# Cross attention with a mixture of experts: the late rows' ids product and two turns placed earlier in TensorE's order

## The chip, the cores and the metric

The kernel runs on one core of a Trainium2 chip. The metric is the device time of one execution in microseconds (us), and lower is better. The core has five engines with instruction streams of their own: TensorE (PE in the profile, its weight loads PEld), VectorE (DVE), ScalarE (ACT), GpSimd (POOL) and SyncE (SP). They meet only at semaphores. Sixteen DMA engines serve all the queues; here the queue of SP (q1 in the profile) carries the loads and the queue of GpSimd (q0) the indirect gathers and scatters.

## The reference, cut to what matters

```python
x = x + xattn(layernorm(x), ctx, ctx, Wq, bq, Wk, bk, Wv, bv, Wo, bo)   # 16 x 128 rows of 256, 16 heads
x1 = layernorm(x)
expert_id = argmax(x1 @ wr + br, -1)                # one of 8 experts for each of the 2048 rows
h = gelu(x1 @ w1[e] + b1[e])                        # 256 -> 1024
y = h @ w2[e] + b2[e]                               # 1024 -> 256
out = x + y[of the row's own expert]
```

Everything is float32. Only the chosen expert's product is needed for a row, so the kernel sorts the rows by expert and computes each row once.

## The kernel before

The first part (to about 160 us) does the attention, one block of 128 rows after the other (`NB` = 16 blocks). For each block it also writes a record (the row and its normalised form) to DRAM and computes the row's eight logits.

The second part works on 18 slots of up to 128 rows. A slot holds rows of one expert (F), or two halves or four quarters of different experts (H, Q). The first three slots (`EARLY` = 3) are filled from the first ten blocks of rows; their ids are known before the attention ends. The other fifteen are the late slots, 3 to 17. Their ids come out of a chain: the last logits, one-hot rows and ranks on VectorE (`choose`, `find_late_places`), then a product on TensorE (`name_late_tokens`, 64 small matmuls, L1255) that turns places into row ids, then VectorE's `take_ids` (L961, L963), which makes the index list, then GpSimd's `gather(3)` to `gather(7)` (L486) one after the other. Each gather fetches 128 rows of 2 KB from the records by an indirect DMA.

For a slot s TensorE does these steps:

- `turn_xe(s)` (L1316): waits for the slot's gather, then two transposes of the gathered rows into a bank of PSUM, `V_BANK`. VectorE copies them out (`take_xe`, L1012; for slots 0 to 2 ScalarE does it). A turn waits until the copy of the turn before it is made.
- `up(s)` (L1334): 32 matmul instructions, rows by the first matrix of the expert, into `H_BANK[s % 2]`; before it TensorE waits for the matrix (1 MB, loaded by SP, L317) and for the copy. ScalarE then applies bias and gelu in two halves, each released by a semaphore after 16 instructions. Split slots use `up_split` and `turn_h`.
- `down(s)` (L1376, L1373): reads the slot's expert number into a register of TensorE, waits for the gelu, 16 instructions by the second matrix, which is in SBUF already. VectorE's `finish(s)` (L1054) adds the residual, and GpSimd's `scatter(s)` (L480) writes the rows out.

SP's loads of first matrices, `load_up_weights(n)`, go into five buffers. Loads 3 and 4 (for slots 3 and 4) are issued as soon as VectorE has named the whole late slots; load 5 and those behind it (split slot 5 takes loads 5 and 6) wait for the naming of the split slots (`name_split_slots`, its last line L957); load n from 5 on also waits until `up` of the slot that used the buffer is done. A load takes about 1.2 us of SP's time, because SP reads the expert's number from SBUF first.

All orders are written out by hand. In TensorE's order the place of the change is the stretch between `count_ranks(1)`, which gives VectorE the ranks, and the loop over the late slots. In that loop, for slot s, TensorE does `up(s + 1)`, `turn_xe(s + 2)`, `down(s)`.

Of the kernel before, what the change touches and what calls it, by code (L numbers as in the profile page):

```python
# [14 lines left out]
def cross_attention_moe_kernel(nc, x, ctxT, wqT, bqT, wkT, bkT, wvT, bv, woT, bo, wr, br, w1, b1T, w2, b2, out):  # L15
# [4 lines left out]
    HD = D // HEADS  # L20
    HG = P // HD
    E, _, F = w1.shape
    FC = F // P
    NTOK = NB * S
# [32 lines left out]
    with ExitStack() as ctx:  # L57
# [169 lines left out]
        def blocks(s):  # L227
            slot = ORDER[s]
            if slot < FULL:
                return [(slot, 0, P)]  # L230
            if slot < FULL + HALVED:
                return [(FULL + 2 * (slot - FULL) + j, P // 2 * j, P // 2 * (j + 1)) for j in range(2)]
            return [(FULL + 2 * HALVED + 4 * (slot - FULL - HALVED) + j, UNIT * j, UNIT * (j + 1)) for j in range(4)]

        def split(s):
            return ORDER[s] >= FULL
# [459 lines left out]
        def _(dve):  # L696
# [309 lines left out]
            with nc.vector.register("dve_0") as r0, nc.vector.register("dve_1") as r1, \  # L1006
# [3 lines left out]
                def take_xe(s):  # L1010
                    dve.wait_ge(sm["xeT_ready"], s + 1)
                    v.tensor_copy(xeT[:, s % 2], V_BANK[:, 0:D].rearrange("p (c s) -> p c s", c=KC))\  # L1012
                        .then_inc(sm["xeT_taken"], 1)

                def experts(s):
                    for j, (t, _, _) in enumerate(blocks(s)):
                        v.reg_load(regs[j], slot_e_i[0:1, t:t + 1])
                    return [nc.s_assert_within(v.snap(regs[j]), 0, E - 1) for j in range(len(blocks(s)))]
# [24 lines left out]
                def add_b2(s, es):  # L1043
                    dve.wait_ge(gathered_in[s], 16)
                    for e, (_, lo, hi) in zip(es, blocks(s)):
                        ins = v.tensor_tensor(gathered[lo:hi, s % GATHERED, 0:D], gathered[lo:hi, s % GATHERED, 0:D], b2_sb[lo:hi, bass.ds(e * D, D)], ALU.add)
                    ins.then_inc(sm["b2_done"], 1)

                def finish(s):
                    dve.wait_ge(sm["b2_done"], s + 1)  # L1050
                    dve.wait_ge(sm["ye_ready"], s + 1)
                    if s >= Y_RING:
                        dve.wait_ge(y_out[s % Y_RING], s // Y_RING * 16)
                    v.tensor_tensor(y_sb[:, s % Y_RING], gathered[:, s % GATHERED, 0:D], Y_BANK[s % 2][:, 0:D], ALU.add)\  # L1054
                        .then_inc(sm["ye_done"], 1)
# [15 lines left out]
                take_xe(3)  # L1071
                es = experts(3)
                add_b2(3, es)
                finish(2)
                take_xe(4)
                for s in range(EARLY, SLOTS):
                    if split(s):
                        add_b1(s, es)
# [14 lines left out]
        def _(pe):  # L1093
# [116 lines left out]
            def project_o(b):  # L1210
                pe.wait_ge(sm["o_done"], b + 1)
                for c in range(KC):
                    ins = t.matmul(U_BANK[:, 0:D], oT[:, c], wo_sb[:, c], start=(c == 0), stop=(c == KC - 1))  # L1213
                ins.then_inc(sm["y_ready"], 1)
# [33 lines left out]
            def name_late_tokens(bank):  # L1248
                pe.wait_ge(sm["rank_taken"], 2)
                pe.wait_ge(sm["place_hot_dve"], 3)  # L1250
                pe.wait_ge(sm["place_hot_pool"], NB - FIRST)
                pe.wait_ge(sm["chosen_done"], 2)
                for b in range(NB):
                    for q in range(UNITS):
                        ins = t.matmul(bank[UNIT * q:UNIT * (q + 1), 0:LATE], low_token[:, b], unit_hot[:, b, :, q],  # L1255
                                       start=(b == 0), stop=(b == NB - 1))
                ins.then_inc(sm["ids_ready"], 1)
# [50 lines left out]
            def turn_xe(s):  # L1308
                pe.wait_ge(gathered_in[s], 16)
                if s == 0:  # L1310
                    pe.wait_ge(sm["v_taken"], NB)
                    pe.wait_ge(sm["ids_taken"], 1)
                if s > 0:
                    pe.wait_ge(sm["xeT_taken"], s)
                for c in range(KC):
                    ins = t.transpose(V_BANK[:, P * c:P * (c + 1)], gathered[:, s % GATHERED, D + P * c:D + P * (c + 1)], ident[:])  # L1316
                ins.then_inc(sm["xeT_ready"], 1)

            def up_ready(s):
                for n in range(first_load[s], first_load[s + 1]):  # L1320
                    pe.wait_ge(w1_in[n % W1_BUFFERS], (n // W1_BUFFERS + 1) * 16)
                pe.wait_ge(sm["xeT_taken"], s + 1)
                if s >= 2:
                    pe.wait_ge(sm["gelu_done"], (s - 1) * 2)

            def up(s, first=0, last=FC):
                if first == 0:
                    up_ready(s)
                    if s == 1:
                        pe.wait_ge(sm["x1_done"], NB)  # L1330
                        pe.wait_ge(sm["logits_taken"], NB - 1)
                for f in range(first, last):
                    for c in range(KC):
                        ins = t.matmul(H_BANK[s % 2][f // 4][:, P * (f % 4):P * (f % 4 + 1)],  # L1334
                                       w1_buf[first_load[s] % W1_BUFFERS][:, c, P * f:P * (f + 1)], xeT[:, s % 2, c],
                                       start=(c == 0), stop=(c == KC - 1))
                    if f % 4 == 3:
                        ins.then_inc(sm["hT_ready"], 1)
# [19 lines left out]
            def down(s, reg):  # L1358
                if split(s):
                    used = [len(blocks(i)) // 2 for i in staging if i <= s]  # L1360
                    pe.wait_ge(sm["w2_copied_act"], sum(used))
                    pe.wait_ge(sm["w2_copied_dve"], sum(used))
                else:
                    t.reg_load(reg, slot_e_i[0:1, ORDER[s]:ORDER[s] + 1])
                    e = nc.s_assert_within(t.snap(reg), 0, E - 1)
                if s >= 2:
                    pe.wait_ge(sm["ye_done"], s - 1)
                for c in range(FC):
                    if c % 4 == 0:
                        pe.wait_ge(sm["gelu_done"], s * 2 + (c // 4 + 1))  # L1370
                    if split(s):
                        for i, (_, lo, hi) in zip(staging[s], blocks(s)):
                            ins = t.matmul(Y_BANK[s % 2][lo:hi, 0:D], hT[:, s % 2, c, lo:hi], w2_block[i][:, c * D:(c + 1) * D],  # L1373
                                           start=(c == 0), stop=(c == FC - 1))
                    else:
                        ins = t.matmul(Y_BANK[s % 2][:, 0:D], hT[:, s % 2, c], w2_flat[:, bass.ds(e * (FC * D) + c * D, D)],  # L1376
                                       start=(c == 0), stop=(c == FC - 1))
                ins.then_inc(sm["ye_ready"], 1)

            with nc.tensor.register("slot_expert_0") as reg0, nc.tensor.register("slot_expert_1") as reg1:  # L1380
                pe.wait_ge(sm["w2_in"], 16 * E)
                pe.wait_ge(sm["slots_done"], 1)
                turn_xe(0)
                turn_xe(1)
                up(0, 0, 4)
                project_o(NB - 1)
                route(NB - 3)
                turn_x1(NB - 2)
                up(0, 4, 8)
                route(NB - 2)  # L1390
                up(1, 0, 2)
                turn_x1(NB - 1)
                up(1, 2, 4)
                route(NB - 1)
                up(1, 4, 8)
                pe.wait_ge(sm["logits_taken"], NB)
                count_ranks(1, RANKS[1])
                turn_xe(2)
                down(0, reg0)
                up(2)  # L1400
                name_late_tokens(IDS[1])
                down(1, reg1)
                pe.wait_ge(sm["slots_done"], 3)
                down(2, reg0)
                turn_xe(3)
                up(3)
                turn_xe(4)
                for s in range(EARLY, SLOTS):
                    if split(s):
                        turn_h(s)  # L1410
                    if s + 1 < SLOTS:
                        if split(s + 1):
                            up_split(s + 1)
                        else:
                            up(s + 1)
                    if s + 2 < SLOTS:
                        turn_xe(s + 2)
                    down(s, (reg0, reg1)[s % 2])
# [29 lines left out]
```

## Time and profile before

| | before |
|---|---|
| time, median of 3 runs | 310.12 us (309.46 to 310.27) |
| the profiled execution: its time | 309.63 us |
| its span, first to last instruction | 307.8 us |
| mean granted clock of TensorE | 0.996 |
| busy: TensorE, VectorE, GpSimd, ScalarE | 93%, 58%, 48%, 45% of the span |
| TensorE's share of the chain of work that ended last | 75% |
| DMA: SP's queue, GpSimd's queue | 46.9%, 6.7% of 16 engines |

The profiled execution has 1.8 us outside its span. Busy shares are averages over the whole span: the second part is what the change is about, and there the timeline has to be read, not the average. In the profile L12 is line 12 of the kernel; a timeline row gives start, duration, engine, line, operation, output and inputs, and how long the engine sat idle before it and what released it.

### The profile page before, as it was taken

The numbers are of one execution on the slowest core, as the hardware profiler recorded it, in microseconds if no ns is written. First come the engines' busy times: TensorE is split into PE (matmuls) and PEld (weight loads), VectorE is DVE, ScalarE is ACT, GpSimd is POOL, SyncE is SP. The second block draws the span as 40 slices with busy tenths as digits, with TensorE's granted clock in tenths as the row PEclk, the third lists the DMA queues.
The fourth block names the chain that finished last, engine by engine and source line by source line (L and its number), as shares of the span: only waits on it lengthen the run. The fifth ranks groups of instructions, "written<-read, shape, count | busy, mean of one in ns | idle before, by whom it ended". The sixth has DMA issues, their size and how long they took to land.

```text
span 307.8 us, 8460 instructions
## 1 busy us (share of the span) xinstructions
PE 285.9 (93%) x3019; PEld 218.3 (71%) x3019; DVE 179.0 (58%) x417; ACT 138.3 (45%) x299; POOL 149.1 (48%) x402
## 2 busy tenths in 40 slices
PE   6799999999999999987789989999999999999990
PEld 6687788787778877865688878558588554484970
DVE  2647787787877888888748311463361355551900
ACT  2555666555565566652452216044544144435230
POOL 5888667777776665686544571222222211111111
PEclk9999999999999999999999999999999999999998
DMA  6994554544450100146215999688599677874000
GB/s 168 324 346 145 175 165 123 164 133 147 137 167 36 37 36 36 36 175 222 86 57 174 332 405 399 241 293 269 200 392 352 222 272 279 293 290 155 2 21 17
DMA packets 29962, 57.88 MB, mean 188 GB/s; under 512 B 2909, under 2 KB 18399, under 8 KB 29792
## 3 DMA queue, kind: packets, MB, share of 16 engines
q1 hardware_dynamic: 26624, 50.34, 46.9%
q0 software_dynamic: 2304, 6.82, 6.7%
q8 instruction: 25, 0.41, 0.5%
q10 hardware_dynamic: 992, 0.17, 0.5%
q14 instruction: 17, 0.14, 0.1%
HBM read 51.04 MB, written 6.55 MB: 187 GB/s over the span
## 4 chain that ended last, share of the span: by engine, by line
PE 75%; DVE 11%; DMA 5%; POOL 4%; issue 3%; SPq 1%; POOLq 0%; DVEq 0%
PE scores_all L1373 9%; PE scores_all L1376 9%; PE bank L1334 7%; PE scores_all L1346 6%; PE scores_all L1185 5%; PE bank L1206 5%; PE scores_all L1103 5%; DVE shared L750 4%; PE bank L1213 4%; PE bank L1122 4%; PE bank L1146 4%; PE scores_all L1334 4%; PE bank L1346 3%; DMA inputs<-records,gather_i 2%; DVE peaks L742 2%
## 5 line engine op out<-in xcount | busy, mean ns | idle before, releaser
L480 POOL DMA_INDIRECT out<-y_sb,scatter_i x18 | 18.2, 1014 | 93.7 <-DVE y_sb L1054 92.8
L1376 PE MATMUL scores_all<-w_sb,hT 128*128 x160 | 36.3, 381 | 1.0 <-issue 1.0
L742 DVE TENSOR_REDUCE peaks<-scores_all 128x16 f32<-128x2048 f32 x16 | 36.7, 2291 | 0.2
L570 ACT ACTIVATE shared<-scores_all 128x2048 f32<-128x2048 f32 x16 | 30.0, 1878 | 14.6 <-PE scores_all L1185 14.6
L1376 PEld LDWEIGHTS scores_all<-w_sb,hT 128*128 128x128 f32 x160 | 29.7, 190 | 5.4 <-issue 1.8
L552 ACT ACTIVATE shared<-bank,bk_pair,own 128x128 f32<-128x128 f32 x64 | 24.1, 457 | 14.0 <-PE bank L1146 14.0
L627 ACT ACTIVATE hT<-hT 128x512 f32<-128x512 f32 x16 | 10.1, 630 | 43.7 <-DVE hT L1032 43.4
L1054 DVE TENSOR_TENSOR y_sb<-inputs,scores_all 128x256 f32<-128x256 f32 x18 | 7.6, 420 | 30.8 <-issue 23.4
L486 POOL DMA_INDIRECT inputs<-records,gather_i x18 | 17.8, 992 | 10.3 <-issue 4.9
L1185 PEld LDWEIGHTS scores_all<-shared 32*128 32x128 f32 x512 | 15.9, 186 | 8.1 <-DVE shared L750 8.1
L1185 PE MATMUL scores_all<-shared 32*128 32x128 f32 x512 | 19.0, 284 | 2.1 <-DVE shared L750 0.6
L605 ACT ACTIVATE hT<-bank,b_sb 128x128 f32<-128x128 f32 x48 | 13.5, 373 | 14.2 <-PE bank L1334 13.1
L1103 PE MATMUL scores_all<-shared 32*128 32x256 f32 x256 | 18.3, 400 | 1.4 <-ACT shared L584 1.3
L1334 PE MATMUL bank<-xeT,shared 128*128 128x128 f32 x160 | 18.8, 275 | 0.7 <-issue 0.7
L390 POOL TENSOR_TENSOR root<-spread,minus_half 128x1 f32<-128x1 f32 x32 | 17.8, 555 | 2.7
L750 DVE SCALAR_TENSOR_TENSOR shared<-bank,top,shared 128x256 f32<-128x256 f32 x32 | 14.0, 480 | 8.4 <-PE bank L1155 8.4
L1334 PEld LDWEIGHTS bank<-xeT,shared 128*128 128x128 f32 x160 | 18.3, 192 | 0.9 <-issue 0.9
L1012 DVE COPY xeT<-bank 128x256 f32<-128x256 f32 x15 | 6.3, 419 | 21.5 <-PE bank L1316 21.5
L1206 PE MATMUL bank<-shared,w_all 128*128 128x128 f32 x128 | 18.3, 286 | 0.0
L1373 PE MATMUL scores_all<-inputs,hT 128*64 128x256 f32 (+1 forms) x160 | 18.3, 382 | 0.0
L1373 PE MATMUL scores_all<-w_all,hT 128*64 128x256 f32 (+1 forms) x80 | 18.3, 382 | 0.0
L1373 PE MATMUL scores_all<-shared,hT 128*64 128x256 f32 (+1 forms) x80 | 18.3, 382 | 0.0
(239 smaller groups left out, 652.4 us busy)
## 6 DMA issues: line engine op xcount, KB each, us to landing
w_own<-in_w SPq DMA_DIRECT2D x18, 1024.0 KB, 6.8
shared<-in_w SPq DMA_DIRECT2D x12, 1024.0 KB, 6.8
w_sb<-in_w SPq DMA_DIRECT2D x8, 1024.0 KB, 5.9
records<-record SPq DMA_DIRECT2D x16, 256.0 KB, 2.3
inputs<-in_x SPq DMA_DIRECT2D x3, 512.0 KB, 7.8
inputs<-in_ctxT SPq DMA_DIRECT2D x3, 512.0 KB, 7.6
b_sb<-in_b SPq DMA_DIRECT2D x1, 1024.0 KB, 9.4
inputs<-records,gather_i POOLq DMA_INDIRECT x18, 6.0
```

The source lines that it names most:

```text
L480: g.indirect_dma_start(out=out[:, :], out_offset=bass.IndirectOffsetOnAxis(ap=scatter_i[:, ORDER[s]:ORDER[s] + 1], axis=0), in_=y_sb[:, s ...
L552: ins = a.activation(k_pair[:, b % 2, c, i], K_BANK[:, P * c:P * (c + 1)], ACT.Identity, scale=own[:, i:i + 1], bias=bk_pair[:, i, c:c + 1])
L570: ins = a.activation(probsT.rearrange("p j h k -> p (j h k)"), scores_all[:], ACT.Exp, scale=SCALE)
L742: ins = v.tensor_reduce(spots, scores_all[:].rearrange("p (j c i k) -> p j c i k", j=STRIPS, c=KC, k=P), AX_X, ALU.max)
L750: ins = v.scalar_tensor_tensor(out=mine, in0=M_BANK[:, 0:D], scalar=top[:, i:i + 1], in1=mine, op0=ALU.mult, op1=ALU.add)
L1103: ins = t.matmul(S_BANK[j][:, PAIR * P * c:PAIR * P * (c + 1)], q_whole[rows, b % 2, c], k_pair[rows, b % 2, c].rearrange("p i k -> p (i k ...
L1185: ins = t.matmul(S_BANK[j][:, P * h:P * (h + 1)], k_pair[rows, b % 2, c, i], q_pair[rows, b % 2, i, c], start=True, stop=True)
L1206: ins = t.matmul(V_BANK[:, P * m:P * (m + 1)], wq_sb[:, c, P * m:P * (m + 1)], xnT[:, c], start=(c == 0), stop=(c == KC - 1))
L1334: ins = t.matmul(H_BANK[s % 2][f // 4][:, P * (f % 4):P * (f % 4 + 1)], w1_buf[first_load[s] % W1_BUFFERS][:, c, P * f:P * (f + 1)], xeT[: ...
L1346: ins = t.matmul(H_BANK[s % 2][half][lo:hi], xeT[:, s % 2, c, lo:hi], buf[:, c, F // 2 * half:F // 2 * (half + 1)], start=(c == 0), stop=( ...
L1373: ins = t.matmul(Y_BANK[s % 2][lo:hi, 0:D], hT[:, s % 2, c, lo:hi], w2_block[i][:, c * D:(c + 1) * D], start=(c == 0), stop=(c == FC - 1))
L1376: ins = t.matmul(Y_BANK[s % 2][:, 0:D], hT[:, s % 2, c], w2_flat[:, bass.ds(e * (FC * D) + c * D, D)], start=(c == 0), stop=(c == FC - 1))
```

## The change

On TensorE, `name_late_tokens` moves from behind `up(2)` to between its instructions 24 and 25. `turn_xe(3)` moves from behind `down(2)` to ahead of it (and ahead of a wait for the naming of the split slots). `turn_xe(4)` moves from behind `up(3)` to ahead of it. On VectorE, `take_xe(4)` moves ahead of `finish(2)`, since its turn now comes earlier. The loads on SP and the gathers on GpSimd are not edited.

```diff
@@ VectorE
                 take_xe(3)
                 es = experts(3)
                 add_b2(3, es)
+                take_xe(4)
                 finish(2)
-                take_xe(4)
                 for s in range(EARLY, SLOTS):
@@ TensorE
                 count_ranks(1, RANKS[1])
                 turn_xe(2)
                 down(0, reg0)
-                up(2)
+                up(2, 0, 6)
                 name_late_tokens(IDS[1])
+                up(2, 6, 8)
                 down(1, reg1)
+                turn_xe(3)
                 pe.wait_ge(sm["slots_done"], 3)
                 down(2, reg0)
-                turn_xe(3)
+                turn_xe(4)
                 up(3)
-                turn_xe(4)
                 for s in range(EARLY, SLOTS):
```

## Rows read from the trace of the kernel before

**Rows 1.** Waits of TensorE from 160 us on: total, times, longest.

```profile
PE bank L1316 <- DMA inputs<-records,gather_i: 0.5, 1, 0.5
```

**Rows 2.** Timeline of TensorE, 162 to 193 us: start, duration, line, operation, count.

```profile
162.49 0.42 PE L1316 MATMUL bank<-ident,inputs 128*128 128x128 f32 x2
163.34 3.71 PE L1376 MATMUL scores_all<-w_sb,hT 128*128 x16 [0.43 <-issue]
166.90 3.73 PE L1334 MATMUL scores_all<-xeT,w_own 128*128 128x128 f32 x32
170.56 0.65 PE L1255 MATMUL bank<-two_uses,low_token 128*32 128x15 f16 x64
171.81 7.17 PE L1376 MATMUL scores_all<-w_sb,hT 128*128 x32 [0.60 <-issue]
179.47 0.44 PE L1316 MATMUL bank<-ident,inputs 128*128 128x128 f32 x2 [0.49 <-DMA inputs<-records,gather_i]
...
185.16 3.81 PE L1334 MATMUL scores_all<-xeT,shared 128*128 128x128 f32 x32 [0.56 <-issue]
188.81 0.38 PE L1316 MATMUL bank<-ident,inputs 128*128 128x128 f32 x2
189.03 3.62 PE L1376 MATMUL scores_all<-w_sb,hT 128*128 x16
192.57 3.65 PE L1346 MATMUL bank<-w_own,xeT 128*64 128x512 f32 x16
```

**Rows 3.** Timeline of VectorE, 168 to 172 us.

```profile
168.44 1.16 DVE L947 TENSOR_TENSOR two_uses<-where,unit_row 128x960 f16<-128x960 f32 x1
...
170.29 0.18 DVE L957 TENSOR_SCALAR slot_e_i<-slot_e 128x20 int32<-128x20 f32 x1
171.30 0.17 DVE L961 COPY ids<-bank 128x15 f32<-128x15 f32 x1 [0.83 <-PE bank L1255]
```

**Rows 4.** Timeline of GpSimd and SP: gathers 0 and 3, slot 7's scatter, loads 3 and 5.

```profile
140.76 1.26 POOL L486 DMA_INDIRECT inputs<-records,gather_i  x1 [0.64 <-POOL gather_i L501]
...
171.97 1.08 POOL L486 DMA_INDIRECT inputs<-records,gather_i  x1 [4.78 <-DVE gather_i L963]
...
226.79 1.02 POOL L480 DMA_INDIRECT out<-y_sb,scatter_i  x1 [6.17 <-DVE y_sb L1054]
...
166.52 0.40 SPq L317 DMA_DIRECT2D shared<-in_w  x1
...
171.68 0.39 SPq L317 DMA_DIRECT2D w_own<-in_w  x1
```

**Rows 5.** DMA view, issue to landing (last number, us): gathers 0 to 2; gather 3.

```profile
inputs<-records,gather_i POOLq DMA_INDIRECT x3, 3.6
...
inputs<-records,gather_i POOLq DMA_INDIRECT x1, 7.5
```

**Rows 6.** DMA view, packets, MB, share: 142.7:142.8, 167.55:167.65, 166:172.96, 173.8:176.4, 176.4:176.45, 229:231.

```profile
q0 software_dynamic: 8, 0.03, 237.0%
...
q1 hardware_dynamic: 8, 0.03, 297.2%
...
q1 hardware_dynamic: 448, 1.77, 77.9%
...
q1 hardware_dynamic: 200, 0.76, 98.2%
...
q0 software_dynamic: 2, 0.01, 146.9%
...
q0 software_dynamic: 1, 0.00, 0.5%
```

**Rows 7.** Stretches 190 to 300 and 300 to 304 us: busy us, counts, granted clock.

```profile
190.00:300.00 110.00, 110.00 (x836) 72.53 (x835) 48.12 (x109) 44.21 (x76) 20.91 (x21) 1.00 0.66 238
...
300.00:304.00 4.00, 0.50 (x3) 0.10 (x1) 0.42 (x1) 0.00 (x0) 0.98 (x1) 1.00 0.09 32
```

**Rows 8.** Timeline of TensorE, 0 to 9 us: its first work.

```profile
1.73 3.99 PE L1225 MATMUL bank<-ident 128*128 128x128 f32 x20 [1.73 <-POOL ident L344]
```

## The prediction, made before the changed kernel ran

> **What bounds the kernel now.** I read the page first (TensorE is on most of the chain that ended last), then TensorE's waits in the second part. Only one of its entries names another engine's work or a transfer: the turn of slot 3 waits 0.5 us for gather 3 [rows 1]. The other gaps are fractions of a microsecond around a register read or VectorE's copy of a turn [rows 2]. Then the stretches: from 190 to 300 us TensorE is busy for all of 110 us at full granted clock [rows 7]. So from `up(4)`, which starts at 185.16, the end is set by TensorE alone, in an order that the change leaves as it is: what moves the start of `up(4)` moves the end by as much. The question is when `up(4)` starts.
>
> Before it lies one chain [rows 2 to 4]. VectorE finishes `unit_hot` at 168.44 + 1.16 = 169.60. TensorE is then in `up(2)` (from 166.90) and comes to the ids' product only at 170.56. VectorE copies the ids at 171.30, GpSimd starts gather 3 at 171.97, and the turn of slot 3 starts at 179.47. TensorE fills nearly all of that time with `down(1)` and `down(2)`, which run without a break from 171.81 to 178.98. The gather is covered by 7.2 us of work, and the exposed rest is the 0.5 us.
>
> **The ids' product, moved.** 24 of the 32 instructions of `up(2)` take 24/32 x 3.66 us (166.90 to 170.56), so TensorE comes to the product at 169.65, just after `unit_hot` is there. I take 169.75 as its start, for the semaphore's way. It lasts 0.65 and ends at 170.40. VectorE took the ids 0.09 after the product's end before (171.30 against 171.21), and it is itself busy with the naming of the split slots until 170.47 [rows 3], so the copy comes at 170.49, 0.81 earlier. Gather 3 starts at 171.97 - 0.81 = 171.16. The bounds: 0 if the product starts no earlier than before, and 0.83, VectorE's whole wait for it, if the naming of the split slots is what ends last. The product itself costs TensorE the same in either place. The last eight instructions of `up(2)` end 0.7 later, and with them the second half of gelu for slot 2 and the release of SP's load 7; the first is needed only by `down(2)`, a `down` later, and SP comes to load 7 after two other loads of 1.2 us. Both cost nothing as long as `down(1)` (3.55 us) lies between.
>
> **The turn of slot 3, moved ahead of `down(2)`.** This is the costly part. `down(1)` starts at 171.81 as before (or up to 0.6 earlier, if its register read now hides behind the rest of `up(2)`) and its 16 instructions last 3.55 (163.34 to 166.90 and 189.03 to 192.57 [rows 2]), so TensorE stands at the turn at 175.36. Behind the turn are queued `down(2)`, the turn of slot 4, `up(3)`, and on VectorE the copies and `finish(2)`. If gather 3 has landed, the new order is the better one. The turn costs 0.22 (188.81 to 189.03), then `down(2)` 3.55 with the copy of slot 3 hidden behind it, the turn of slot 4 0.22, then `up(3)` 3.65 (185.16 to 188.81) with the copy of slot 4 hidden behind it. `up(4)` then starts at 175.36 + 7.64 = 183.00, which is 2.16 earlier than 185.16. If it hasn't, `down(2)` no longer covers the wait, and its register read, which can't run ahead of a blocked turn, shows too: from the turn of slot 2 to `down(0)` it is 0.85 from start to start (162.49 to 163.34) in place of 0.22. With T the start of the turn, `up(4)` starts at T + 0.85 + 3.55 + 0.22 + 3.65 = T + 8.27. Against 185.16 the change breaks even at T = 176.89. Before, T was 179.47. So the gather has to come 2.6 us earlier, and its issue comes only 0.8 earlier.
>
> **When gather 3 lands.** Gathers 0 to 2 took 3.6 us from issue to landing, gather 3 took 7.5 [rows 5]. The packets say why [rows 6]. Gather 0's first packet came at 142.7, 0.7 after its instruction ended (140.76 + 1.26 [rows 4]). For gather 3 that would be 171.97 + 1.08 + 0.7 = 173.75, but from 173.8 to 176.4 there is not one packet of GpSimd's queue, while SP's queue moves 0.76 MB, most of a load; the first two come in 176.40 to 176.45. The lag is 2.65 us. 
> After the change, gather 3's packets are due at 171.16 + 1.08 + 0.7 = 172.94. The load that was ahead of it, load 5, isn't touched: it hangs on the naming of the split slots, is issued at 171.68 [rows 4], and a load's first packet comes 1.03 after its issue (166.52 to 167.55 [rows 4, 6]), so at 172.71. It still leads by 0.2 us, where it led by 1.0. Nearest to what is seen is therefore the same lag, the whole chain shifted by 0.81: T = 178.66. The bounds are no shift (T = 179.47) and no lag.
>
> **The sum.** T = 178.66 gives `up(4)` at 186.93, 1.77 later than before. In words: TensorE now idles from 175.36 to 178.66, 3.3 us, and shows 0.6 us of a register read; against that stand the 0.5 of the old wait and 1.6 of waits for the two copies, which are hidden now (179.47 to 185.16 is 5.69, less 3.65 for `up(3)` and twice 0.22 for the turns). The reordered `finish(2)` runs behind the copy of slot 4; its scatter waits for it, and nothing needs its result or its buffer before slots 4 and 5. It costs nothing while the loop's first `up` and `down` lie between. The profiled execution's 309.63 becomes 311.40. That execution lies 0.49 under the median of the runs (310.12), on which the same sum gives 311.89; I give 311.5. If the register read hides after all, the loss is 1.14 in place of 1.77.
>
> **The rivals.**
>
> *Gather 3 gets ahead of load 5 (faster).* For: the lead is 0.2 us, and each engine still has some of load 4 before it: loads 3 and 4 are 2.10 MB and 1.77 MB of it has gone by 172.96 [rows 6], which leaves five packets an engine, about 1.0 us. If the gather's packets come next, it lands 3.6 + 1.0 us after 171.16, at 175.8, and `up(4)` starts 1.1 earlier: 308.5. With no wait at all it is 2.16, 307.5. Against: the landing takes all 16 engines, and one on which load 5 is ahead is enough to lose it. It decides from T = 176.89 down. The Trainium skill has a rule that leads here (DMA: Bandwidth & Descriptors, Queues, rings and completion order): an engine goes round the queues with work and changes after a whole packet, which it puts at typically 9 to 17 descriptors; a load's share would be about one of them, so the gather would go in when load 4 ends, and the time would be that of this rival. By that rule, though, gather 3 should have gone ahead of load 5 on the engines that finished load 4 after 173.75, and the trace has no packet of it until 176.4.
>
> *In between (the same).* The gather is fetched when only part of load 5 is: T between 175.96 and 177.82, within 0.93 us of no change, 309.6. For: a lead of 0.2 us need not suffice for 16 packets. Within 0.3% (0.93 us) is about what a measurement of this kernel can't tell from no change.
>
> *The product gains nothing.* If TensorE or VectorE comes to the ids no earlier, T stays at 179.47: 2.58 slower, 312.2. It is the upper end of the forecast.
>
> *The stall costs the clock (slower still).* TensorE has no such idle time in the second part now. At the start of the kernel 20 transposes took 3.99 us, 0.2 each [rows 8], where later two take 0.22 together [rows 2]: that is half rate, and some 4 us of work at it costs 1.8 more: 313.2. Against: from 300 to 304 us TensorE is busy for only 0.5 us and the granted clock is still 1.00 [rows 7], the higher level of 2.4 GHz. The Trainium skill (TensorE: Matmul & The Clock Gate, Part 1: The HAM clock gate) holds that an idle TensorE falls to half its clock; this trace shows it at full clock up to 304 us, 3.5 us of idle time included.
>
> **How the numbers follow.** Forecast (T over 177.82, clock kept) 0.55; clock lost 0.05; in between 0.20; gather ahead 0.20. Slower by over 0.3% is 0.60, within 0.20, faster 0.20. The forecast's own range is 310.3 (the register read hidden and a shorter tail of the gather) to 312.7 (no gain, on the median). For 8 in 10 it has to take in the same and most of the faster case: 308.4 to 312.7. Left out are the lost clock and the best of the faster case.
>
> **What the profile after would show.** The ids' product starts at 169.7 to 169.8, the copy at 170.5, gather 3 at 171.2. TensorE's waits have the turn of slot 3 behind the gather with about 3 us (0.5 before). GpSimd's queue has no packet before about 175.6, and the gather takes near 7.5 us again. `down(2)` starts 0.85 behind the turn; `up(3)` and `up(4)` follow with no gap, `up(4)` at about 186.9, and TensorE is full from there. The forecast is wrong if the gather lands within 6 us of its issue, or if something later takes the shift up.

## The result and the profile after

The changed kernel takes 313.22 us, the median of 6 runs (312.66 to 314.40), against 309.84 us for the kernel before in the same runs: ratio 1.0109, 95% interval 1.0088 to 1.0129, 3.4 us slower. The profiled execution took 313.34 us with a span of 311.5 (before 309.63 and 307.8). Forecast were 311.5 and at most 312.7.

TensorE's waits from 160 us on; the first row answers to [rows 1]:

```profile
PE bank L1316 <- DMA inputs<-records,gather_i: 3.7, 1, 3.7
PE scores_all L1376 <- issue: 0.6, 2, 0.4
```

TensorE's timeline (start, duration, line, operation, count), against [rows 2]:

```profile
166.84 2.84 PE L1334 MATMUL scores_all<-xeT,w_own 128*128 128x128 f32 x24
169.69 0.64 PE L1255 MATMUL bank<-two_uses,low_token 128*32 128x15 f16 x64
170.26 1.16 PE L1334 MATMUL scores_all<-xeT,w_own 128*128 128x128 f32 x8
171.26 3.62 PE L1376 MATMUL scores_all<-w_sb,hT 128*128 x16
178.56 0.69 PE L1316 MATMUL bank<-ident,inputs 128*128 128x128 f32 x2 [3.68 <-DMA inputs<-records,gather_i]
179.45 5.88 PE L1376 MATMUL scores_all<-w_sb,hT 128*128 x16 [0.20 <-issue]
185.16 0.38 PE L1316 MATMUL bank<-ident,inputs 128*128 128x128 f32 x2
185.38 3.74 PE L1334 MATMUL bank<-xeT,shared 128*128 128x128 f32 x32
188.96 3.74 PE L1334 MATMUL scores_all<-xeT,shared 128*128 128x128 f32 x32
```

VectorE's id copy, gather 3 on GpSimd and loads 5 to 7 on SP, against [rows 3, 4]:

```profile
170.43 0.17 DVE L961 COPY ids<-bank 128x15 f32<-128x15 f32 x1
...
171.10 1.08 POOL L486 DMA_INDIRECT inputs<-records,gather_i  x1 [3.96 <-DVE gather_i L963]
...
171.62 2.77 SPq L317 DMA_DIRECT2D w_own<-in_w  x3
```

The DMA view: gather 3 from issue to landing, and the packets (count, MB, share) in 172.86 to 175.2 and in 175.2 to 175.4 us, against [rows 5, 6]:

```profile
inputs<-records,gather_i POOLq DMA_INDIRECT x1, 7.4
...
q1 hardware_dynamic: 198, 0.75, 106.0%
...
q0 software_dynamic: 1, 0.00, 5.0%
```

Stretches: length, busy time and count of TensorE's matmuls, its weight loads, VectorE, ScalarE and GpSimd, then the granted clock, DMA share, GB/s; against [rows 7]:

```profile
171.00:174.90 3.90, 3.88 (x20) 3.11 (x19) 0.82 (x4) 1.14 (x4) 2.99 (x3) 1.00 1.04 323
174.90:177.00 2.10, 0.00 (x0) 0.00 (x0) 0.42 (x1) 0.00 (x0) 1.69 (x2) 1.00 0.88 334
177.00:178.50 1.50, 0.00 (x0) 0.00 (x0) 0.00 (x0) 0.00 (x0) 1.19 (x2) 0.51 0.95 377
178.50:183.80 5.30, 5.04 (x12) 3.78 (x13) 0.85 (x2) 0.00 (x0) 3.01 (x4) 0.50 1.03 410
183.80:190.00 6.20, 6.20 (x51) 5.93 (x50) 0.75 (x2) 1.88 (x7) 1.99 (x2) 1.00 0.68 271
190.00:304.00 114.00, 114.00 (x867) 76.24 (x865) 48.89 (x111) 46.63 (x84) 20.91 (x21) 1.00 0.66 236
```

What is to be seen: the product, the ids and the gather all come 0.9 us earlier, the gather takes 7.4 us (7.5 before), and TensorE stands still in front of the turn for 3.7 us. In that stall the granted clock falls from full (2.4 GHz) to half (1.2 GHz), at 177.0, and stays there to 183.8. So `down(2)`, the first long work behind the stall, takes 5.71 us from its start to the start of what follows (179.45 to 185.16) in place of 3.55. `up(4)` starts at 188.96, 3.80 later than at 185.16, and the span is 3.7 longer: from 190 us on TensorE is full, as before.

### The profile page after: what moved, and what is told of

It is laid out like the page before. It is cut to its first block, busy times and chain, and to the rows that moved or that the text cites. A ratio compares the mean times of both kernels' runs of the same rounds, so it can differ in the third digit from the quotient of the medians.

```text
span 311.5 us, 8460 instructions
## 1 busy us (share of the span) xinstructions
PE 289.1 (93%) x3019; PEld 220.2 (71%) x3019; DVE 178.7 (57%) x417; ACT 138.3 (44%) x299; POOL 149.3 (48%) x402
## 4 chain that ended last, share of the span: by engine, by line
PE 74%; DVE 13%; POOL 5%; DMA 3%; issue 2%; ACT 1%; POOLq 0%; DVEq 0%; ACTq 0%
PE scores_all L1376 10%; PE scores_all L1373 9%; PE bank L1334 7%; PE scores_all L1346 6%; PE scores_all L1185 5%; PE scores_all L1103 5%; PE bank L1206 5%; DVE shared L750 4%; PE bank L1146 4%; PE bank L1213 4%; PE bank L1122 4%; PE bank L1346 3%; DMA inputs<-records,gather_i 2%; PE scores_all L1334 2%; DVE peaks L742 2%
## 5 line engine op out<-in xcount | busy, mean ns | idle before, releaser
L1376 PE MATMUL scores_all<-w_sb,hT 128*128 x160 | 38.6, 397 | 0.6 <-issue 0.6
L1376 PEld LDWEIGHTS scores_all<-w_sb,hT 128*128 128x128 f32 x160 | 31.1, 200 | 6.0 <-issue 1.7
```

## The experiments

The clock also falls away from the change: in nine of the fourteen profiles it is at half for 3.4 or 6.8 us somewhere in the first part (in `ids_only` from 145.1 to 148.5 us). The profile of the kernel before shows no such fall, but the mean granted clock of its other executions goes from 0.975 to 0.997. This blurs the times. So each kernel is also measured by its stage: from the start of `up(2)` to the start of `up(4)` in its one profile. That is 18.26 before (166.90 to 185.16) and 22.12 after (166.84 to 188.96). Times are medians; ratios are to the kernel before, in runs on the same chip, and are not the quotient of the two medians.

| | time, before | ratio (95%) | stage | TensorE's wait for a transfer, us |
|---|---|---|---|---|
| before | | | 18.26 | gather 3, 0.5 |
| after | 313.22, 309.84 | 1.0109 (1.0088 to 1.0129) | 22.12 | gather 3, 3.7 |
| ids_only | 309.98, 310.64 | 0.9988 (0.9963 to 1.0012) | 17.17 | no gather |
| turns_only | 315.44, 310.64 | 1.0146 (1.0120 to 1.0172) | 21.99 | gather 3, 3.4 |
| fill_30 | 311.66, 310.64 | 1.0046 (1.0031 to 1.0060) | 19.68 | (filled) |
| loads_late | 310.67, 310.64 | 1.0015 (0.9991 to 1.0039) | 17.40 | gather 3, 1.1 |
| lead | 311.00, 310.55 | 1.0013 (0.9982 to 1.0043) | 17.84 | gather 3, 1.5 |
| load4_late | 310.28, 310.61 | 0.9987 (0.9959 to 1.0014) | 16.12 | load 6, 1.7 |
| reg_early_fill | 310.72, 310.61 (one run) | | 19.56 | gather 3, 0.6 |
| turn4_back_fill | 311.95, 310.61 (one run) | | 20.55 | gather 3, 0.2 |
| late_mid_turn | 309.84, 310.55 | 0.9978 (0.9952 to 1.0005) | 18.10 | gathers 3 and 4, 2.3 |
| mid_turn | 308.80, 310.61 | 0.9930 (0.9903 to 0.9958) | 15.45 | load 6, 1.7 |
| mid_turn_lead | 308.45, 310.55 | 0.9950 (0.9919 to 0.9981) | 16.41 | gather 4, 0.8 |
| mid_turn_reg | 308.08, 310.55 | 0.9904 (0.9867 to 0.9940) | 15.42 | load 6, 0.7 |

**Which half of the change costs: ids_only and turns_only.** The first is the kernel before with the product's move alone:

```diff
-                up(2)
+                up(2, 0, 6)
                 name_late_tokens(IDS[1])
+                up(2, 6, 8)
```

> Only the ids' product is moved up; the turns of slots 3 and 4 stay behind the downs that covered gather 3. My theory (the loss comes from the turn that blocks TensorE, not from the product): gather 3 is issued 0.8 us earlier and lands at about 178.5, the second down ends at about 178.4 because its first one starts 0.5 earlier, the turn follows at once, and up(4) starts about 0.9 us earlier than before: 308.9 us, 0.9 under the kernel before. Rival (the product between the parts of up(2) is itself what costs, by its place or by the later gelu): no gain or a loss, 310 us or more, with a gap on TensorE after it.

TensorE's timeline of `ids_only`:

```profile
168.50 2.84 PE L1334 MATMUL scores_all<-xeT,w_own 128*128 128x128 f32 x24
...
172.92 7.07 PE L1376 MATMUL scores_all<-w_sb,hT 128*128 x32
179.98 0.44 PE L1316 MATMUL bank<-ident,inputs 128*128 128x128 f32 x2
...
185.67 3.81 PE L1334 MATMUL scores_all<-xeT,shared 128*128 128x128 f32 x32 [0.56 <-issue]
```

The turn follows the downs at once, with no wait for the gather, and the stage is 1.1 us shorter. The median is 0.7 lower, with an interval that takes in no change and a cost of at most 0.12% (0.4 us). So the loss doesn't come from the product's move. `turns_only` is the reverse (the changed kernel with all of `up(2)` ahead of the product).

> Only the turns are moved up, and the ids' product stays behind all of up(2). My theory: the gather lands where it did before (turn of slot 3 at 179.5), TensorE stands idle from 175.4, some 4.1 us, the granted clock falls in it, and up(4) starts at 179.5 + 8.3 + 2.1 = 189.9, 4.7 us later than before: 314.5 us. Rival (the product's move is the cause of the loss): within 0.5 us of the kernel before, 310 us.

It is 4.8 us slower by the medians. Its stage is 3.7 longer in the profiled execution, where the gather landed half a microsecond sooner than I had put it. Its stretches:

```profile
178.60:182.00 3.40, 0.00 (x1) 0.01 (x1) 0.42 (x1) 0.00 (x0) 2.49 (x4) 1.00 1.02 413
182.00:183.40 1.40, 0.94 (x4) 0.68 (x5) 0.44 (x2) 0.00 (x0) 1.09 (x2) 1.00 1.01 372
183.40:186.80 3.40, 3.40 (x9) 2.70 (x9) 0.41 (x1) 0.00 (x0) 2.33 (x3) 0.50 1.02 387
186.80:190.00 3.20, 3.20 (x24) 2.96 (x23) 0.75 (x2) 0.00 (x0) 0.00 (x0) 1.00 0.93 371
```

Here the clock fell after the stall, when TensorE had been at work again for 1.4 us, and came back 3.4 us later. The loss comes with the turns.

**What the clock is worth: fill_30.** The changed kernel, with work for TensorE while it waits:

```diff
                 down(1, reg1)
+                pe.wait_ge(sm["ids_taken"], 2)
+                for _ in range(30):
+                    t.transpose(M_BANK[:, 0:P], ident[:], ident[:])
                 turn_xe(3)
```

> The changed kernel with 30 transposes of the identity, about 0.11 us each, on TensorE between down(1) and the turn of slot 3, so that TensorE is not idle while it waits; the transposes' result is not used. Theory that the clock's fall is a separate price on top of the wait: the turn stays at 178.6, the granted clock stays at full, down(2) lasts 3.6 us in place of 5.7, up(4) starts at 186.9 and the time is 311.4 us, 1.8 over the kernel before and 1.9 under the changed one. Rival (down(2) is slow for another reason, for instance its weights or its register read behind the turn): the time stays at 313.2.

Its stretches and timeline:

```profile
174.90:178.50 3.60, 3.48 (x32) 3.20 (x30) 0.42 (x1) 0.00 (x0) 2.69 (x4) 1.00 0.89 344
178.50:187.00 8.50, 8.04 (x55) 7.34 (x56) 1.60 (x4) 1.14 (x4) 4.91 (x6) 1.00 1.03 409
```

```profile
178.50 0.44 PE L1316 MATMUL bank<-ident,inputs 128*128 128x128 f32 x2
179.40 3.72 PE L1376 MATMUL scores_all<-w_sb,hT 128*128 x16 [0.46 <-issue]
182.95 0.38 PE L1316 MATMUL bank<-ident,inputs 128*128 128x128 f32 x2
```

The turn comes no earlier, but the clock stays at full and `down(2)` is back at 3.55. From the turn to `up(4)` it is 8.24 (178.50 to 186.74), where the changed kernel needs 10.40 (178.56 to 188.96): the clock's fall is worth 2.2 us. What is left, 1.4 us of stage and 0.46% of time (0.31 to 0.60), is the wait and the register read, less what the hidden copies and the earlier product save.

**The wait's other terms: reg_early_fill and turn4_back_fill.** Both are `fill_30` with one more edit. In the first, `down` takes the number read before the turn:

```diff
+                t.reg_load(reg0, slot_e_i[0:1, ORDER[2]:ORDER[2] + 1])
+                e2 = nc.s_assert_within(t.snap(reg0), 0, E - 1)
                 turn_xe(3)
                 pe.wait_ge(sm["slots_done"], 3)
-                down(2, reg0)
+                down(2, reg0, e2)
```

In the second, the turn of slot 4 is back in its old place, and VectorE's copy with it, behind `finish(2)`:

```diff
-                turn_xe(4)
                 up(3)
+                turn_xe(4)
```

> As fill_30 (30 transposes of the identity while TensorE waits, their result not used), with the register read of down(2) ahead of the turn of slot 3. Theory that the 0.85 to 0.9 from the turn to down(2) is 0.2 of turn and 0.6 of register read: down(2) starts 0.2 to 0.3 after the turn, and up(4) starts 19.0 after up(2)'s start, against 19.7 in fill_30. Rival (the gap is the turn's own, for instance its PSUM write): still 0.9.

> As fill_30, with the turn of slot 4 and its copy back in their old places (behind up(3), behind finish(2)). My theory: up(3) still follows down(2) at once, but up(4) waits for the copy as it did before, so up(4) starts 0.7 later, 20.4 after up(2)'s start, against 19.7. Rival (moving the turn of slot 4 gains nothing, or finish(2) behind the copy costs): 19.7 or less.

The first, then the second:

```profile
178.91 0.44 PE L1316 MATMUL bank<-ident,inputs 128*128 128x128 f32 x2 [0.60 <-DMA inputs<-records,gather_i]
179.18 3.65 PE L1376 MATMUL scores_all<-w_sb,hT 128*128 x16
```

```profile
178.63 0.44 PE L1316 MATMUL bank<-ident,inputs 128*128 128x128 f32 x2 [0.18 <-DMA inputs<-records,gather_i]
...
187.60 3.81 PE L1334 MATMUL scores_all<-xeT,shared 128*128 128x128 f32 x32 [0.56 <-issue]
```

From turn to `down(2)` it is 0.27 in place of 0.90, so 0.63 is the register read. The stage as a whole missed its number (19.56 for 19.0), since the gather landed 0.6 later in that execution. With the turn of slot 4 back, `up(4)` starts 8.97 behind the turn in place of 8.24: its move gains 0.73, as expected.

**Why the gather takes 7.4 us: loads_late, load4_late and lead.** SP's loads are held back, the rest is the changed kernel. `loads_late` holds load 5 and those behind it until gather 3 has landed:

```diff
                     if n == first_load[first_split]:
                         sp.wait_ge(sm["slots_done"], 3)
+                        sp.wait_ge(gathered_in[EARLY], 16)
```

`lead` holds them only until VectorE has made the scatter list, some 0.5 us behind the gather list, with `sp.wait_ge(sm["scatter_ready"], 2)` in that line's place. `load4_late` holds load 4 as well, behind the read of its expert's number:

```diff
                     e = nc.s_assert_within(sp.snap(reg), 0, E - 1)
+                    if n == EARLY + 1:
+                        sp.wait_ge(gathered_in[EARLY], 16)
```

> The changed kernel, with SP waiting for gather 3 to have landed before it issues load 5 and those behind it. Theory that gather 3 is held back by load 5: nothing is queued behind load 4, the gather's packets come at about 173 and it lands within 4 to 5 us of its issue at 171.1, so that the turn of slot 3 starts at 175 to 176, with at most 1 us of waiting and the full clock; up(4) starts at 183.0 to 184.0, 1.2 to 2.2 earlier than before: 307.7 to 308.7 us. Rival (the gather takes 7.5 us for its own descriptors or for the records, whatever the loads do): the turn at 178.6, the clock falls, 313.2 us. A second rival: the delayed loads 5 and 6 arrive after slot 5 needs them, which would show as a new wait of TensorE for a load.

> The changed kernel, with load 4 too (and so all behind it) held on SP until gather 3 has landed. Theory that what SP's queue has handed over goes first: with no load in flight the gather takes the 3.6 us of gathers 0 to 2 and lands at 7.9 to 8.2 from the start of up(2), just when down(1) ends; TensorE doesn't wait for it, and up(4) starts at 15.7 to 16.5 where load 4 allows: 1.8 to 2.6 us under the kernel before. Rival: load 4, issued 7 us later, arrives after up(4) wants it, a new wait of 1 to 3 us, and the time is that of the kernel before or above.

> The changed kernel, with SP starting load 5 only after VectorE has made the scatter list (some 0.5 us after the gather list), so that load 5 is issued about 1 us later than in the changed kernel and its first packet comes 0.8 us behind gather 3's in place of 0.2 ahead. Theory that it is who comes first that decides: the gather lands as in loads_late, some 5 to 5.5 us after its issue, the turn of slot 3 starts 9.2 to 9.8 after up(2)'s start (11.7 in the changed kernel), the wait is 1.2 to 1.8 us with the clock kept, and up(4) starts at 17.5 to 18.1: 0.2 to 0.8 us under the kernel before. Rival (a load that follows within a microsecond shares the engines evenly and holds the gather as long): the turn at 11 or later, the clock lost in most executions, 312 us or more.

Gather 3 from issue to landing in `loads_late`:

```profile
inputs<-records,gather_i POOLq DMA_INDIRECT x1, 4.8
```

in `lead`:

```profile
inputs<-records,gather_i POOLq DMA_INDIRECT x1, 5.2
```

and in `load4_late`:

```profile
inputs<-records,gather_i POOLq DMA_INDIRECT x1, 3.5
```

With no load in flight it is 3.5, near the 3.6 of gathers 0 to 2 [rows 5]. With the rest of load 4 ahead and load 5 held it is 4.8 to 5.2 (`loads_late`, and `mid_turn` and `mid_turn_reg` below). With load 5 close behind it is 5.2 and 4.8 (`lead`, and `mid_turn_lead` below). With SP's loads as before it is 6.9 to 7.6 (the other eight kernels). In `lead` load 5 is issued 1.6 us behind the gather (174.21 and 172.60), after the change 0.5 (171.62 and 171.10): a microsecond in SP's issue moves the landing by some 2 us.

The stages of `lead` (17.84) and `load4_late` (16.12) lie within what was expected. `loads_late` missed: its gather landed as expected, but its stage (17.40) is 0.9 us shorter than before, for the 1.2 to 2.2 expected, with 1.1 us of wait and the register read left. In `load4_late` the delayed loads made a new wait. I had looked for it at load 4; it stands at slot 5, which waits 1.7 us for load 6. As times, all three missed: none shows a gain clear of no change. The interval of `loads_late` (from 0.9991) even leaves out the 0.9 us, 0.28%, that its stage gains, and its profile is of its fastest execution. Whether other executions of `loads_late` and `lead` lost the clock in the wait of 1.1 to 1.5 us stays open: both profiles kept it there, and the mean clocks go from 0.976 to 0.996.

**A better order: the turn inside `down(2)`.** Two transposes go between two instructions of `down(2)`, so that the down covers the gather and the copy hides too.

```diff
                 for c in range(FC):
+                    if c == 4 and turn is not None:
+                        turn_xe(turn)
...
-                turn_xe(3)
                 pe.wait_ge(sm["slots_done"], 3)
-                down(2, reg0)
+                down(2, reg0, 3)
```

That is `mid_turn`, which also holds the loads as `loads_late` does. `mid_turn_reg` has the hold behind the read of load 5's expert, as in `load4_late`. `mid_turn_lead` has the hold of `lead` and `c == 6`, `late_mid_turn` no hold and `c == 7`.

> As loads_late (load 5 and later wait for gather 3), and the turn of slot 3 stands in the middle of down(2), after 8 of its 16 instructions, in place of ahead of it. Counted from the start of up(2): the gather lands at 9.2 as in loads_late, the first half of down(2) ends at 9.8, so TensorE never waits, the register read hides behind down(1), both copies hide, and up(4) starts at 15.7, against 18.3 in the kernel before and 17.4 in loads_late. Time: 2.6 us under the kernel before. Rival (the delayed loads or the clock eat the gain): up(4) at 17 or more, or a new wait of TensorE for a load behind it, and less than 1 us of gain.

> The changed kernel with the turn of slot 3 after 14 of the 16 instructions of down(2), the loads as in the changed kernel. Theory that the loss is only that down(2) no longer covered the wait: gather 3 lands 11.7 after up(2)'s start as in the changed kernel, TensorE stands at the turn at 11.1, waits 0.6 us, keeps its clock, and up(4) starts at 16.3: 2.0 us under the kernel before. Rival (the turns and the product moved up lose something of their own): up(4) at 18 or later, no gain.

> The order of lead on SP, and the turn of slot 3 after 12 of the 16 instructions of down(2). The turn would stand at 10.6 after up(2)'s start, and the gather has landed: no wait, up(4) at 15.5 to 15.7, and load 6 comes some 5 us earlier than in mid_turn, so slot 5 doesn't wait for it. 2.6 us under the kernel before. Rival: the gather lands after 10.6 (as in lead's rival), or slot 5 waits for a load: a gain of 1.5 us or less.

> As mid_turn, with SP reading load 5's expert ahead of its wait for gather 3, so that loads 5 to 7 are issued 1.2 us earlier. Theory that the 1.7 us wait ahead of slot 5 in mid_turn is load 6 arriving late: it falls to about 0.5, and the time is 1.2 us under mid_turn's, 3 us under the kernel before. Rival (the wait is VectorE's copy or a gelu): still 1.7, and the time of mid_turn.

TensorE's waits in `late_mid_turn`:

```profile
PE bank L1316 <- DMA inputs<-records,gather_i: 2.3, 2, 1.5
```

in `mid_turn`:

```profile
PE bank L1347 <- issue: 1.7, 1, 1.7
```

and in `mid_turn_reg`:

```profile
PE bank L1348 <- issue: 0.7, 1, 0.7
```

Load 6, issue to landing, in `mid_turn`, issued at 179.76:

```profile
w_own<-in_w SPq DMA_DIRECT2D x1, 1024.0 KB, 12.4
```

`late_mid_turn` missed: I had left out what is late next. Its turn of slot 3 waits 0.8 (0.6 forecast), and then the turn of slot 4 waits 1.5 for gather 4, which before stood behind `up(3)`. Its stage is 18.10 for 16.3. `mid_turn_lead` has the same wait for gather 4, 0.8, and a stage of 16.41 for 15.7. `mid_turn` has its stage (15.45) but gives 1.7 back at slot 5, whose product starts at 192.26, just after load 6 has landed (192.16); its median is 1.8 us under the kernel before, for 2.6 forecast. In `mid_turn_reg` load 5 is issued 9.3 after `up(2)`'s start in place of 10.8, and slot 5 gives back 0.7. It beats both kernels: 308.08 us, 0.96% under the kernel before by the ratio (0.60 to 1.33), 2.5 us by the medians.

## Why the prediction was wrong

The steps that held:

- **The product** started at 169.69 (169.75 put), the ids were copied at 170.43 (170.49), the gather started at 171.10 (171.16).
- **The gather**: no packet of GpSimd's queue before 175.2 (175.6 put), the turn at 178.56 (178.66). That the turn fits to 0.1 us is in part luck. Gather 3's packets were due at 172.88, so the lag was 2.3 us for the 2.65 put, and from the first packet to the turn it was 3.4 us in place of 3.1 (176.4 to 179.47). Load 5 kept its lead, and `lead` shows that the lead decides. The Trainium skill (DMA: Bandwidth & Descriptors, Queues, rings and completion order) has an engine change queues after a whole packet, and I had worked out from it that the gather would go in when load 4 ends. The trace disagrees with that: of the 2.10 MB of loads 3 and 4, 1.72 had gone by 172.86, and SP's queue moved 0.75 MB more in 172.86 to 175.2, which is the rest of load 4 and about a third of load 5, with no packet of the gather among it.
- **The wait and the register read**: 3.7 us for 3.3, because `down(1)` started 0.55 earlier, the bound that was named; the read 0.89 from turn to down for 0.85.
- **The hidden copies and `finish(2)`**: `up(3)` and `up(4)` followed without a gap.

The step that failed is the duration of `down(2)` in the sum, 3.55 at full clock, and with it the rival "the stall costs the clock", which I gave 0.05. `down(2)` measured 5.71, and `fill_30`, which differs in the filled wait alone, shows that the half clock behind the stall is the reason. Counted from the turn, `up(4)` was put at 8.27 and came at 10.40; without the 2.13 it would have been 1.7 late, the 1.77 of the sum, and `fill_30` gives that case 1.4. The rival's own price was near: 1.8 put, 313.2 us in all. That the total fits to 0.02 us is luck.

What misled me was one row: 300 to 304 us with 3.5 us of idle time and the granted clock at 1.00 [rows 7]. I read it as a length of idle time that does no harm. But the row stops before the idle time does. These are the next two rows of that view, of the kernel before:

```profile
304.00:306.00 2.00, 0.00 (x0) 0.00 (x0) 0.00 (x0) 0.00 (x0) 0.00 (x0) 0.85 0.00 0
306.00:307.80 1.80, 0.00 (x0) 0.00 (x0) 0.00 (x0) 0.00 (x0) 0.00 (x0) 0.50 0.00 0
```

TensorE's last matmul ends at 300.5 us; at 305.4, in the same idle time, the clock falls to half and stays there to the end of the span. Read to its end, the stretch that I set against the rival speaks for it. How long idle time may last without a fall can't be read from it either: the clock fell 2.1 us after the last matmul ended in the changed kernel (174.9 to 177.0), and in `turns_only`, after 3.4 us of idle time, only when work had gone on again for 1.4 us.

The fall behind the stall is not chance. In all six executions of the changed kernel the mean granted clock was 0.976 to 0.981, and in all six of `fill_30` 0.989 to 0.994; of 74 executions of the kernel before that ran beside the experiments 8 were at 0.981 or less. (The mean takes in the idle end of the span too, which was at half clock for 2.4 us before and 4.8 us after.) The Trainium skill (TensorE: Matmul & The Clock Gate, Part 1: The HAM clock gate) holds that an idle TensorE falls to half its clock. This trace agrees, with 0.50 to 0.51 from 177.0 to 183.8 us, and so does the end of the trace before; the sentence deserved more than the row that I set against it.

## What to carry to other kernels

A step that waits for a transfer, placed ahead of the work that covered the transfer, costs the whole wait, what the engine could have done during the work that it now does behind the wait (here a register read of 0.6 us), and on TensorE perhaps the clock, which cost 2.2 us here, more than the 1.4 us that were left without it. Before moving such a step up, compute when the transfer lands: here an indirect gather whose first packet was due 0.2 us behind that of a 1 MB load landed 2 us later than one that came ahead of it. If a wait has to be covered, put the waiting step between two instructions of the work that covers it, and ask which transfer is late next. And a row that is to show that idle time does no harm has to be read to the end of the idle time: here the clock fell 1.4 us after the row's end.

## What the runs showed of the hardware

Behind the stall half clock lasted 6.8 us in the profile of the changed kernel (177.0 to 183.8) and 3.4 in that of `turns_only` (183.4 to 186.8), with work from 178.5 and from 182.0 on. Counted from the turn to `up(4)`, 8.24 in `fill_30`, that cost 2.2 us (10.40) and 1.7 us (9.93), so the price is not the same each time. The clock fell 2.1 us after the last matmul in the stall, and 4.9 and 2.5 us after the last matmul of the kernels before and after (300.5 to 305.4, 304.2 to 306.7). Transposes of an identity, whose result nobody reads, kept the clock at full through a wait of 3.6 us.
